# Rows dispatched to sorted slots by 32 scattering transfers, in place of gathers in the expert loop

### Which function is being tuned?

```python
gate_logits = jnp.einsum('bsd,de->bse', x, gate_w) + gate_b      # x is the layer-normed x1
weights, indices = jax.lax.top_k(gate_logits, 2)
weights = jax.nn.softmax(weights, axis=-1)
h = jnp.einsum('bsd,edh->ebsh', x, w1) + b1[:, None, None, :]
xh, gh = jnp.split(h, 2, axis=-1)
act = jax.nn.silu(gh) * xh
out_e = jnp.einsum('ebsf,efd->ebsd', act, w2) + b2[:, None, None, :]
sel = jnp.take_along_axis(out_e, indices[..., None], axis=2)
return x1 + jnp.sum(sel * weights[..., None], axis=2)
```

### What was edited?

The rows of x are no longer gathered tile by tile. Once the slots are known, GpSimd issues 32 indirect transfers (16 tiles times two choices, 128 rows each) that write the normalised rows to their slots in x_rows, in memory that the SP queue has filled with zeroes before (6400 rows). When all 32 have landed, SP loads the sorted tiles with plain transfers into a ring of eight places in ctx_sb. In the loop GpSimd only scatters the results. TensorE's warm-up ahead of the loop waits for the 32 transfers as well and has 20 repeats instead of 6. The low parts of w1 for experts 2 to 7 are computed ahead of the loop, and the last quarter of w1 is loaded to another buffer.

```diff
--- before.py
+++ after.py
@@ -39,8 +39,9 @@
 XT = 256
 MAX_TILES = (CH * TOK - E) // XT + E
 HALVES = XT // P
-AHEAD = 3
-NCOL = HALVES * (MAX_TILES + AHEAD)
+LOADS = MAX_TILES + 2
+XRING = 8
+NCOL = HALVES * (MAX_TILES + 1)
 HOT_STARTS = (0, NT // 4, NT // 2, NT - NT // 4, NT - NT // 8)
 HOT_PARTS = tuple(zip(HOT_STARTS, HOT_STARTS[1:] + (NT,)))
 QUAD = D // 4
@@ -155,11 +156,11 @@
 
 
 def build(nc, x, ctx_in, wq, bq, wk, bk, wv, bv, gate_w, gate_b, w1, b1, w2, b2, cst, nyq, out, mem_scale):
-    xn_dram = nc.dram_tensor("xn_rows", [TOK, D], F32, kind="Internal").ap()
+    x_dram = nc.dram_tensor("x_rows", [XT * LOADS, D], F32, kind="Internal").ap()
     y_rows = CH * TOK + P * NCOL
     y_dram = nc.dram_tensor("y_rows", [y_rows, D], F32, kind="Internal").ap()
     tiles = lambda ap: ap.rearrange("(t p) d -> p t d", p=P)
-    x_t, ctx_t, out_t, xn_t = tiles(x), tiles(ctx_in), tiles(out), tiles(xn_dram)
+    x_t, ctx_t, out_t, xs_t = tiles(x), tiles(ctx_in), tiles(out), tiles(x_dram)
 
     with ExitStack() as ctx:
         def sb(name, shape, dt=F32):
@@ -196,7 +197,7 @@
         w1_spare = sb("w1_spare", [P, 2, 2 * FF])
         w2_sb = sb("w2_sb", [P, E * FC, D])
         pair_in = lambda ap: ap.rearrange("p (e t) d -> p e (t d)", e=2)
-        w1_pair = [pair_in(x1_sb[:]), w1_spare[:], pair_in(x_sb), pair_in(q_sb)]
+        w1_pair = [pair_in(x1_sb[:]), w1_spare[:], pair_in(x_sb), w1_spare[:]]
         b1_rows = sb("b1_rows", [E * 2 * FC, P])
         b2_sb = sb("b2_sb", [P, E, D])
         b1_col = sb("b1_col", [P, E * 2 * FC])
@@ -246,11 +247,12 @@
         by_choice = lambda ap: ap.rearrange("p (j t) a c -> p j t a c", j=CH)
         row = sb("row", [P, 6, NCOL])
 
-        lists_all = sb("lists_all", [P, MAX_TILES + 2 * AHEAD, 2, HALVES], I32)
+        lists_all = sb("lists_all", [P, NCOL], I32)
         taken, taken_a = sb("taken", [1, 2]), sb("taken_a", [1, 1])
-        lists_now = sb("lists_now", [P, 2, 2, HALVES], I32)
-
-        xg, y_sb = spec[:, 0], spec[:, 1]
+        lists_now = sb("lists_now", [P, 2, HALVES], I32)
+
+        y_sb = spec[:, 1]
+        x_ring = ctx_sb[:].rearrange("p (k h) d -> p k h d", h=HALVES)
         xT_hi = sb("xT_hi", [P, XT], F32R)
         xT_lo = sb("xT_lo", [P, XT], F32R)
         act, silu = prod1, prod2
@@ -304,13 +306,14 @@
         dft_done, spec_ready, qk_done, v_done, prod1_ready, half1_ready, prod2_ready, half2_ready, sums_ready, att_done, x1_ready = (
             sem(n) for n in ("dft_done", "spec_ready", "qk_done", "v_done", "prod1_ready", "half1_ready", "prod2_ready",
                              "half2_ready", "sums_ready", "att_done", "x1_ready"))
-        var2_ready, sd2_ready, scale2_ready, xn_ready, xn_out, x1_turned, x1T_ready, gate_done = (
-            sem(n) for n in ("var2_ready", "sd2_ready", "scale2_ready", "xn_ready", "xn_out", "x1_turned",
+        var2_ready, sd2_ready, scale2_ready, xn_ready, slots_ready, x1_turned, x1T_ready, gate_done = (
+            sem(n) for n in ("var2_ready", "sd2_ready", "scale2_ready", "xn_ready", "slots_ready", "x1_turned",
                              "x1T_ready", "gate_done"))
         gap_ready, gap_exp, rowsum_ready, counted, bounds_ready, hot_hi_ready, hot_p_ready, hot_c_ready, hots_ready, listed, rows_ready = (
             sem(n) for n in ("gap_ready", "gap_exp", "rowsum_ready", "counted", "bounds_ready", "hot_hi_ready", "hot_p_ready", "hot_c_ready", "hots_ready",
                              "listed", "rows_ready"))
-        gathered = [[sem(f"gathered{par}{h}") for h in range(HALVES)] for par in range(2)]
+        dispatched, pads_clear = sem("dispatched"), sem("pads_clear")
+        x_loaded = [sem(f"x_loaded{par}") for par in range(2)]
         scattered = [[sem(f"scattered{par}{h}") for h in range(HALVES)] for par in range(2)]
         x_moved, xT_turned, xT_hi_ready, xT_ready, up_done, silu_ready, act_ready, down_done, y_ready = (
             sem(n) for n in ("x_moved", "xT_turned", "xT_hi_ready", "xT_ready", "up_done", "silu_ready", "act_ready", "down_done", "y_ready"))
@@ -338,14 +341,22 @@
                          b2.rearrange("e d -> (e d)").partition_broadcast(P)).then_inc(small_in, 16)
             sp.dma_start(w2_sb[:], w2.rearrange("e (c f) d -> f (e c) d", f=P)).then_inc(w2_in, 16)
 
+            sp.wait_ge(warm_ready, 1)
+            sp.dma_start(x_dram.rearrange("(p r) d -> p r d", p=P), warm[:].bitcast(F32).unsqueeze(1).to_broadcast(
+                [P, HALVES * LOADS, D])).then_inc(pads_clear, 16)
             sp.wait_ge(x1_ready, G)
             load_w1(2)
-            for c in range(4):
-                sp.wait_ge(xn_ready, 4 * (c + 1))
-                sp.dma_start(xn_t[:, 4 * c:4 * c + 4, :], q_sb[:, 4 * c:4 * c + 4, :]).then_inc(xn_out, 16)
-
-            sp.wait_ge(xn_out, 64)
+            sp.wait_ge(w1_ready, 4)
             load_w1(3)
+
+            sp.wait_ge(dispatched, CH * NT * 16)
+            for t in range(LOADS):
+                par = t % 2
+                if t >= 2:
+                    sp.wait_ge(x_loaded[par], t // 2 * 16)
+                if t >= XRING:
+                    sp.wait_ge(x_moved, t - XRING + 1)
+                sp.dma_start(x_ring[:, t % XRING], xs_t[:, HALVES * t:HALVES * t + HALVES, :]).then_inc(x_loaded[par], 16)
 
             sp.wait_ge(bounds_ready, 1)
             last = sp.value_load(bounds[0:1, E - 1:E], min_val=E, max_val=MAX_TILES)
@@ -735,8 +746,9 @@
             st.settle()
             for j in range(CH):
                 st.done(nc.vector.tensor_reduce(slot[:, j * NT:(j + 1) * NT], rt[:, 2 + j], AX, ALU.add))
-            op(cp, slot_i[:, 0, :], slot[:])
-            st.settle()
+            st.settle()
+            cp(slot_i[:, 0, :], slot[:]).then_inc(slots_ready, 1)
+            v.wait_ge(slots_ready, 1)
             st.done(ts(slot_i[:, 1, :], slot_i[:, 0, :], 7, None, ALU.logical_shift_right))
             st.done(ts(slot_i[:, 2, :], slot_i[:, 0, :], P - 1, None, ALU.bitwise_and))
             op(cp, slot_f[:], slot_i[:, 1:3, :])
@@ -755,21 +767,22 @@
                    iota_b[:].unsqueeze(1).unsqueeze(1).to_broadcast(shape_lo),
                    slot_lo[:, :, first:end].unsqueeze(3).to_broadcast(shape_lo), ALU.is_equal).then_inc(hots_ready, 1)
 
-            by_tile = lambda ap: ap.rearrange("p (t h) -> p t h", h=HALVES)
+            v.wait_ge(w1_ready, 2)
+            for e in range(2, 4):
+                low_part(e)
             v.wait_ge(listed, 1)
             op(cp, row[:, 5, :], bank[:, 7, 0:NCOL])
             st.settle()
             st.done(stt(row[:, 0, :], bank[:, 7, NCOL:2 * NCOL], float(P), row[:, 5, :], ALU.mult, ALU.add))
             st.done(ts(row[:, 3, :], row[:, 5, :], float(P), float(-P), ALU.is_ge, ALU.mult))
-            op(stt, row[:, 4, :], row[:, 0, :], float(-P), row[:, 3, :], ALU.add, ALU.add)
             st.done(stt(row[:, 1, :], bank[:, 7, NCOL:2 * NCOL], 0.0, C("dummy"), ALU.is_equal, ALU.mult))
-            st.settle()
-            ts(lists_all[:, 0:MAX_TILES + AHEAD, 0, :], by_tile(row[:, 4, :]), 0.0, None, ALU.max).then_inc(rows_ready, 1)
             op(ts, row[:, 5, :], row[:, 5, :], float(NT), -1.0, ALU.mult, ALU.add)
             op(tt, row[:, 5, :], row[:, 5, :], bank[:, 7, NCOL:2 * NCOL], ALU.add)
             op(stt, row[:, 2, :], row[:, 3, :], (CH * NT - 1.0 / P) / CH, row[:, 5, :], ALU.mult, ALU.add)
             st.settle()
-            stt(lists_all[:, AHEAD:, 1, :], by_tile(row[:, 2, :]), float(CH), by_tile(row[:, 1, :]), ALU.mult, ALU.add).then_inc(rows_ready, 1)
+            stt(lists_all[:], row[:, 2, :], float(CH), row[:, 1, :], ALU.mult, ALU.add).then_inc(rows_ready, 1)
+            for e in range(4, E):
+                low_part(e)
 
             def keep_xT(n):
 
@@ -779,7 +792,7 @@
             def move_x(n):
 
 
-                cp(x_now[:], xg[:, bass.ds(n % 2, 1)].rearrange("p o h d -> p (o h) d")).then_inc(x_moved, 1)
+                cp(x_now[:], x_ring[:, bass.ds(n % XRING, 1)].rearrange("p o h d -> p (o h) d")).then_inc(x_moved, 1)
 
 
             def end_of(e):
@@ -787,15 +800,10 @@
 
             v.wait_ge(bounds_ready, 1)
             ends = [end_of(0), end_of(1)]
-            v.wait_ge(w1_ready, 2)
-            for e in range(2, 4):
-                low_part(e)
-            for h in range(HALVES):
-                v.wait_ge(gathered[0][h], 16)
+            v.wait_ge(x_loaded[0], 16)
             move_x(0)
             keep_xT(0)
-            for h in range(HALVES):
-                v.wait_ge(gathered[1][h], 16)
+            v.wait_ge(x_loaded[1], 16)
             move_x(1)
             ends.append(end_of(2))
             for e in range(E):
@@ -814,13 +822,10 @@
                         v.wait_ge(scattered[1][h], ((t + 1) // 2) * 16 + 16)
                     tt(y_sb[:, bass.ds(t % 2, 1)].rearrange("p o h d -> p (o h) d"), bank[:, 5:7, 0:D],
                        b2_sb[:, e:e + 1, :].to_broadcast([P, HALVES, D]), ALU.add).then_inc(y_ready, 1)
```

(74 more changed lines are left out.)

### What did one profiled run look like?

One profiled execution on the slowest core, in us unless ns is written; L12 is line 12 of the kernel. 1 busy time (PEld: TensorE's weight loads), 2 busy tenths in 40 slices (PEclk: granted clock), 3 DMA queues, 4 the chain that ended last, 5 costly groups with the idle time before them and its releaser, 6 DMA issues.

```text
span 235.3 us, 4809 instructions
## 1 busy us (share of the span) xinstructions
PE 185.4 (79%) x1430; PEld 169.9 (72%) x1430; DVE 148.6 (63%) x405; ACT 96.6 (41%) x235; POOL 140.7 (60%) x237
## 2 busy tenths in 40 slices
PE   7999998999982009699999998979897989895000
PEld 5989976888882017599999997979786988794000
DVE  0778839899988897546665654564465544444165
ACT  0276662311505949234543343534342534342062
POOL 0010489689970001757878888887888878888300
PEclk9999999999997555799999999999999999999755
DMA  6999800000005550111121112112121113232295
GB/s 199 279 399 359 224 0 0 0 3 1 0 20 180 173 184 0 45 47 32 43 48 45 45 48 52 45 46 43 47 47 45 45 45 49 53 45 46 64 360 145
DMA packets 14366, 20.87 MB, mean 89 GB/s; under 512 B 2672, under 2 KB 9360, under 8 KB 14352
## 3 DMA queue, kind: packets, MB, share of 16 engines
q1 hardware_dynamic: 9968, 14.19, 18.7%
q0 software_dynamic: 3008, 5.87, 10.6%
q10 hardware_dynamic: 1376, 0.64, 1.1%
HBM read 15.74 MB, written 4.95 MB: 88 GB/s over the span
## 4 chain that ended last, share of the span: by engine, by line
POOL 32%; DVE 22%; PE 15%; issue 14%; DMA 12%; POOLq 2%; ACT 1%; SPq 1%; DVEq 1%; ACTq 0%
POOL y_rows L942 13%; POOL spec L924 10%; DVE prod L604 6%; DMA y_rows<-spec,lists_now 5%; DMA ctx_sb<-in_ctx 5%; DMA xq<-y_rows 2%; PE bank L1185 2%; POOL taken L919 2%; DVE half L625 2%; POOL lists_now L934 2%; PE bank L993 2%; DVE shared_a L754 1%; PE bank L1171 1%; PE bank L1172 1%; PE bank L1175 1%
## 5 line engine op out<-in xcount | busy, mean ns | idle before, releaser
L493 ACT ACTIVATE prod<-bank,b_col 128x256 f32<-128x256 f32 x84 | 39.9, 475 | 65.5 <-PE bank L1175 65.5
L1171 PE MATMUL bank<-xT_hi,w_hi 128*128 128x256 f32 x168 | 49.4, 294 | 0.0
L942 POOL DMA_INDIRECT y_rows<-spec,lists_now x42 | 41.9, 997 | 9.7 <-issue 9.6
L1175 PE MATMUL bank<-xT_lo,w_hi 128*128 128x256 f32 x168 | 47.4, 282 | 0.0
L1172 PE MATMUL bank<-xT_hi,w_lo 128*128 128x256 f32 x168 | 47.4, 282 | 0.0
L1185 PE MATMUL bank<-w_sb,prod 128*128 128x128 f32 x336 | 42.3, 279 | 5.5 <-DVE prod L807 5.4
L924 POOL DMA_INDIRECT spec<-xn_rows,lists_now x40 | 40.3, 1007 | 9.2 <-issue 8.4
L1185 PEld LDWEIGHTS bank<-w_sb,prod 128*128 128x128 f32 x336 | 39.1, 192 | 8.5 <-DVE prod L807 8.4
L807 DVE SCALAR_TENSOR_TENSOR prod<-bank,b_col,prod 128x256 f32<-128x256 f32 x84 | 36.2, 479 | 8.5 <-ACT prod L493 6.1
L1171 PEld LDWEIGHTS bank<-xT_hi,w_hi 128*128 128x128 f32 x168 | 32.1, 191 | 0.1
L1172 PEld LDWEIGHTS bank<-xT_hi,w_lo 128*128 128x128 f32 x168 | 32.0, 191 | 0.1
(11 more groups left out here) (181 smaller groups left out, 324.1 us busy)
## 6 DMA issues: line engine op xcount, KB each, us to landing
xq<-in_L_ffn_w SPq DMA_DIRECT2D x2, 1024.0 KB, 4.8
xq<-y_rows SPq DMA_DIRECT2D x2, 640.0 KB, 5.1
xq<-in_x SPq DMA_DIRECT2D x2, 512.0 KB, 6.5
x_sb<-in_L_ffn_w SPq DMA_DIRECT2D x1, 1024.0 KB, 6.6
w_spare<-in_L_ffn_w SPq DMA_DIRECT2D x1, 1024.0 KB, 11.7
xn_rows<-xq SPq DMA_DIRECT2D x4, 256.0 KB, 2.3
xq<-y_rows SPq DMA_DIRECT2D x2, 384.0 KB, 4.8
y_rows<-spec,lists_now POOLq DMA_INDIRECT x42, 2.3
```

The source lines that it names most:

```text
L493: nc.scalar.activation(silu[:, c, :], bank[:, c, XT:2 * XT], ACT.Silu, bias=b1_col[:, e * 2 * FC + FC + c:e * 2 * FC + FC + c + 1]).then_i ...
L942: nc.gpsimd.indirect_dma_start(out=y_dram, out_offset=bass.IndirectOffsetOnAxis(ap=lists_now[:, par, 1, h:h + 1], axis=0), in_=y_sb[:, par ...
L1171: mm(dst, w1_hi[:, e, cols], xT_hi[:], start=True, stop=False)
L1175: last = mm(dst, w1_hi[:, e, cols], xT_lo[:], start=False, stop=True)
```

### How long did it take before?

| | |
|---|---|
| median of 3 runs | 237.6 us (235.29 to 239.15) |
| profiled execution, its own time | 237.15 us |
| its span | 235.3 us |
| PE busy | 185.4 us (79%) |
| DVE busy | 148.6 us (63%) |
| ACT busy | 96.6 us (41%) |
| POOL busy | 140.7 us (60%) |
| scattering transfers L942 | x42, 997 ns each |
| gathers L924 | x40 and x6, 1007 and 1054 ns each |
| write of 256 KB of xn_rows, issue to landing | 2.3 us |

### What was predicted before the run?

Bounds: the chain from slots to the loop's first tile, then GpSimd's two gathers and two scatters a tile. From 237.6 us, +39.0 to the first transpose, -1.0 first tile, -11.3 loop: 264.3 us; predicted 264, range 256 to 271.

### Did it help?

Run time went up by 12.4%.

The changed kernel takes 265.74 us (median of 10 runs, 264.32 to 267.11), the kernel before 236.87 us in the same sessions (median of 10 runs, 235.07 to 239.15). The ratio is 1.1244, with a 95% interval of 1.1201 to 1.1287: slower by 12.4%. The profiled execution has a span of 263.9 us, against 235.3.

The account below looks back on a forecast made before the run.

Parts of the forecast that it names:

- What a transfer costs: Dispatch ahead of the loop: neighbouring indirect transfers start 1.35 us apart, in the loop 1.3 us.
- The way in which the forecast might have failed: Dispatch: transfers issued at 0.5 us each, dispatch and warm-up 27 us, kernel about 238.6 us; within 2% had chance 0.02.
- The whole dispatch: Between slots known (83.8) and the loop: 32 indirect transfers take 41.6 us, the last landing at about 126.6.
- the statement that the low parts run where nothing waits for them: Ahead of the loop: the zeroes and low parts of w1 run where nothing waits for them; no time added.
- The warm-up: TensorE after the last transfer: 20 repeats take 9 to 14 us, taken as 10, hiding a tile load of 2.3.
- the first tile: Start of the expert loop: a first tile at full clock gives back 1 us.
- The gain in the loop: Expert loop: TensorE sets 4.85 us a tile instead of GpSimd's 5.73; 97.0 us instead of 108.3 returns 11.3.
- The sum: Whole kernel: 237.6 + 39.0 - 1.0 - 11.3 = 264.3 us.
- the start: Stage from the kernel's start to slots known: forecast change 0.
- the end's: Stage from the last y to the kernel's end: forecast change 0.

### Why was the prediction right, and where its terms were off?

The kernel got slower because every tile of the expert loop now waits for 32 indirect transfers that GpSimd issues one after another. Once its list matmuls were done, TensorE stood idle for 39.2 us until the last of them had landed. From the slots to the first transpose it is 57.3 us instead of 13.8: 46.8 us until the last transfer has landed, then 10.6 us of warm-up, behind which the already loaded tile waits for 8.1 us. With 16 transfers instead of 32 the kernel took 243.2 us instead of 265.7; the stretch from the slots to the last issue shrank by 20.4 us. With the warm-up let go after 23 of the 32 transfers it took 256.7 us. The loop, in which GpSimd now issues two transfers a tile instead of four, gives back only 14.2 us.

Point by point:

- **What a transfer costs.** Forecast 1.3 us of GpSimd's time each, taken from the gathers and scatters of the kernel before. Right: 0.97 us and 0.30 us between two, 1.27 in the undisturbed stretch. With half the rows in each transfer it is 0.89 us instead of 0.97, so the price hangs mostly on their number. The way in which the forecast might have failed, transfers issued at 0.5 us each, did not come: they run back to back with the same 0.30 us between them as in the loop.
- **The whole dispatch.** Forecast 42.8 us from the slots to the last landing, measured 46.8. This term was too small by 4.0 us, because neighbouring work was left out: VectorE builds the one-hot matrices and the low parts of w1 in the same stretch, and transfers beside these took up to 2.04 us. All 32 took 35.2 us of GpSimd's time, against 31.0 at 0.97 each; of these 4.2 us three transfers beside the one-hot matrices make 2.3 and three beside the low parts 1.9. With VectorE's work moved 11 us later the slow transfers moved with it, and the kernel took 264.4 us. So the statement that the low parts run where nothing waits for them left out their price: nothing waits for them, but GpSimd is slowed by them.
- **The warm-up.** Forecast 10 us, on the path, with the tile's load hidden behind it. Measured 10.6 us, and shown on the path by the 8.0 us that the span lost when the warm-up was started after 23 of the 32 transfers. Behind it the first tile runs at full clock, for which 1.0 us was forecast to come back: it was 1.6. Before, TensorE was granted 0.50 of its clock in the first tile, from 99 to 101 us; now it is 1.00 from 140 us on.
- **The gain in the loop.** Forecast 4.85 us a tile instead of 5.73, and 11.3 us in all. The mechanism is right: the period is 4.82 us, and with two unused gathers a tile put back it is 5.52, in a kernel of 277.6 us. That brings back 12.1 of the 14.9 us that the changed kernel gained between the first and the last tile's scatter. Of the rest 2.3 us lie in four tiles of the kernel before in which a low part of w1 held GpSimd up (6.00 to 6.45 us instead of 5.55), which the forecast did not speak of. The sum was off by 2.9 us, since the forecast took the scatter at 215.17 us for the last tile's. It was the last but one's; the last y was formed at 216.44 us. From 105.95 that makes 110.5 us, not 108.3, and another 0.7 us came from 20 periods of 96.3 us instead of 97.0. Before, the scatter of the last y also had to wait for GpSimd (1.65 us from the y to its scatter at 218.09, now 0.86), which is most of the 0.9 us that the end gained.
- **The sum.** 264.3 us forecast, 265.7 measured. That it is as near as this is in part luck, as the misses cancel: the dispatch was forecast too short by 4.0, the warm-up by 0.6 and the start by 1.7 us, the loop's gain too small by 2.9, the first tile's by 0.6 and the end's by 0.9. That leaves 1.9 us, which is what the two spans differ by (28.6) over what was forecast (26.7); and the forecast set out from 237.6 us, where the kernel before took 236.9 in the sessions of the result.

The 3.3 MB of zeroes did no harm that the stages show: the stretch up to 66 us agrees between the traces within 0.05 us.

The Trainium skill, page "SBUF — State Buffer", section "Who interferes with whom", says that a VectorE instruction with two inputs in SBUF contends with a GpSimd instruction that reads SBUF, and that one with at most one such input, outside the two-port modes, does not. The trace agrees on who is slowed: transfers beside the one-hot comparisons and the low parts (two inputs in SBUF) took up to 2.04 us, while the scatters of the loop, beside operations that read PSUM, keep a median of 0.98. The section's words "fully blocks" are said of VectorE's two-port modes; the rows of the last section fit them for these two-input operations too, as a slowed transfer waits for about the rest of the one VectorE instruction that runs when it starts. The Trainium skill, page "DMA: Bandwidth & Descriptors", section "Anatomy of one DMA — SWDGE (gpsimd) path", calls descriptor generation small against a completion of about 2 us. The trace agrees on the completion (2.2 us from the start of a transfer to its landing), but GpSimd is busy for 0.97 of these 2.2 us, which is not small; for 32 in a row the landings overlap and GpSimd's 1.27 us each is what adds up.

### What carries over to other kernels?

Moving a per-tile cost out of a loop into a block ahead of it turns work that was nearly hidden (here 0.7 us of a tile's 5.5 stood out) into work that is wholly exposed: price the block as count times the issuing engine's time for one, with the gap to the next, and compare it with what stood out. Let the first consumer wait for what it needs and no more, and have a warm-up run beside the last transfers instead of after them. When taking a loop's length from a chain of waits, count the periods before naming a row the last one.

### What did the runs show that was not expected?

**The price of an indirect transfer hardly depends on its rows.** 128 rows took 0.968 us, 64 rows 0.894 us (medians), and 0.30 us lie between two in both; fewer rows than 64 were not run.

**VectorE stretches GpSimd's issuing, by the rest of one instruction.** 0.97 us become up to 2.04 us beside one-hot comparisons on bf16 and float32 subtractions of 1024 columns (1.22 us each, two in a row here). How much is a matter of when the transfer starts. The changed kernel:

```profile
96.09 0.97 POOL L922 DMA_INDIRECT x_rows<-xq,slot_i  x1 [0.30 <-issue]
96.49 2.35 DVE L596 TENSOR_TENSOR w_lo<-xq,w_hi 128x1024 fp32r<-128x1024 f32 x2
97.36 1.19 POOL L922 DMA_INDIRECT x_rows<-xq,slot_i  x1 [0.31 <-issue]
100.91 2.36 DVE L596 TENSOR_TENSOR w_lo<-w_spare,w_hi 128x1024 fp32r<-128x1024 f32 x2 [2.08 <-ACT w_hi L410]
101.39 1.59 POOL L922 DMA_INDIRECT x_rows<-xq,slot_i  x1 [0.30 <-issue]
```

When the transfer at 97.36 started, the first of the two subtractions (96.49 to 97.71) had 0.35 us to go, and the transfer took 0.22 us longer than 0.97. At 101.39 it was 0.74 us to go and 0.62 longer; for the fourth transfer, which started at 92.47 beside a subtraction from 92.45, 1.20 and 1.07. The second subtraction of the pair adds nothing, and the transfer at 96.09, which had started before the first, took its 0.97 us. With half of the rows in each transfer the fourth started 0.05 us before the subtraction instead of 0.02 behind it, and was not slowed:

```profile
92.42 0.90 POOL L922 DMA_INDIRECT x_rows<-xq,slot_i  x1 [0.30 <-issue]
92.47 2.41 DVE L596 TENSOR_TENSOR w_lo<-w_spare,w_hi 128x1024 fp32r<-128x1024 f32 x2
```

The kernel before had the same in its loop. In the tile that starts at 129.17 us it was not a transfer but the small copy of the lists that started beside the low part and took 0.65 us instead of 0.20; that tile took 6.00 us, the usual one 5.55. In the tile of 6.45 us it was a gather:

```profile
130.85 1.22 DVE L585 TENSOR_TENSOR w_lo<-xq,w_hi 128x1024 fp32r<-128x1024 f32 x1
131.46 0.65 POOL L934 COPY lists_now<-lists_all 128x4 int32 x1
...
177.91 1.22 DVE L585 TENSOR_TENSOR w_lo<-xq,w_hi 128x1024 fp32r<-128x1024 f32 x1
178.20 1.82 POOL L924 DMA_INDIRECT spec<-xn_rows,lists_now  x1 [0.15 <-DVE x_now L782]
```

**TensorE's clock fell at two different places under the same work.** Windows of 2 us (us; busy time and instructions of the engines; granted clock; DMA), first the kernel before, then the changed one:

```profile
66.00:68.00 2.00, 2.00 (x21) 1.98 (x20) 1.93 (x6) 0.00 (x0) 1.69 (x4) 1.00 0.07 16
68.00:70.00 2.00, 1.37 (x13) 1.27 (x13) 1.72 (x10) 0.00 (x0) 1.67 (x4) 1.00 0.14 33
```

```profile
66.00:68.00 2.00, 2.00 (x19) 1.98 (x19) 1.93 (x6) 0.00 (x0) 1.69 (x4) 0.94 0.06 16
68.00:70.00 2.00, 1.82 (x8) 1.70 (x9) 1.75 (x10) 0.00 (x0) 1.68 (x4) 0.50 0.13 33
```

In the changed kernel it went from 2.4 to 1.2 GHz between 66 and 68 us, in the kernel before only after 73, and up to 67 both run the same instructions on TensorE. The last attention matmuls then take longer, the residual comes at 71.46 us instead of 70.35, and the slots are known 1.7 us later. Of the five experiments two (16 transfers, VectorE later) kept the full clock there and had their slots at 83.3 and 83.6 us; the other three lost it and had them at 85.4 to 85.7. So these 1.7 us are not shown to belong to the change; why the clock falls at one place or the other stays open.
